# Softmax on all partitions by one matmul with ones, and a later place for batch 2's last mix, in an eight-core AdaLN/FFN kernel

### What does this kernel compute?

```python
def reference(x, cond, ...):                      # x 32x128x2048, cond 32x128
    h = gelu(cond @ W0 + b0); h = gelu(h @ W1 + b1)
    att = softmax(h @ W2 + b2)                    # 32 x 8
    agg_w = einsum('bk,koi->boi', att, weight)    # a 128x128 mixing matrix for each batch
    agg_b = att @ bias_k                          # 32 x 128
    y = einsum('boi,bih->boh', agg_w, x) + agg_b[:, :, None]
    base = y @ W_base.T + b_base
    wts = sparsemax(y @ W_router.T + b_router)    # 8 experts
    hid = einsum('bsd,edr->bser', y, lora_A)
    return x + base + einsum('bser,bse,ero->bso', hid, wts, lora_B)
```

### Which lines change?

The last layer of the attention network (128 hidden values to 8 logits) was a matmul with the 4 batches on partitions; the softmax ran on 4 partitions, a transpose brought it to 8, a diagonal was formed, and a matmul with ones spread it to 128 partitions, another forming agg_b. Now VectorE multiplies the hidden values with W2 on all partitions (128 x 32 terms), one matmul with ones behind chunk 6 sums them, so that all partitions hold all logits, and the softmax runs there. agg_b is formed by VectorE from a transposed copy of bias_k (`bk_t`, 128 x 8, loaded element by element). The small steps stand at other chunks, the steps of split-ahead in the second block are 3 to 2 at one place, and the mix of batch 2 in the last block moves from behind chunk 7 of batch 3 to behind batch 3's lora products. VectorE splits batch 3's sum before it finishes batch 2.

```diff
@@ -65,9 +65,9 @@
 CP_END = CP_B0 + 2
 
 
-PE_HIDDEN1, PE_HIDDEN2, PE_LOGITS, PE_TRANSPOSE, PE_SPREAD = 2, 3, 4, 7, 9
+PE_HIDDEN1, PE_HIDDEN2, PE_LOGITS = 2, 3, 6
 ACT_GELU1, ACT_GELU2, ACT_EXP = 5, 6, 8
-DVE_MAX, DVE_NORM, DVE_DIAGONAL, DVE_COPIES = 7, 8, 9, 10
+DVE_LAST_LAYER, DVE_MAX, DVE_NORM = 6, 8, 9
 PROD_HOME = 6
 
 
@@ -76,10 +76,10 @@
 LORA_SPLIT, LORA_REST = 3, 6
 
 
-AHEAD = [None, [3, 3, 4, 3, 3, 3, 4, 5], [5, 5, 5, 5, 5, 5, 5, 5], [5, 5, 5, 5, 5, 5, 5, 5]]
+AHEAD = [None, [3, 3, 4, 3, 2, 3, 4, 5], [5, 5, 5, 5, 5, 5, 5, 5], [5, 5, 5, 5, 5, 5, 5, 5]]
 
 PACK_AFTER, SMALL_AFTER, KERN_AFTER = 2, 4, 7
-LORA_AFTER, BIAS_AFTER = 10, 12
+BK_AFTER, LORA_AFTER, BIAS_AFTER = 9, 10, 12
 RES_AFTER = [14, 15, 22, 29, 39]
 BIAS_AT = 7
 EARLY_CHUNKS = 3
@@ -91,7 +91,7 @@
 
 LAST_MIX_AT = {(0, 4): 0, (0, 7): 1, (0, 10): 2, (0, 13): 3}
 OWN_LORA_AT = {(1, 3): 0, (2, 3): 1, (3, 3): 2}
-OWN_MIX_AT = {(1, 7): 0, (2, 7): 1, (3, 7): 2}
+OWN_MIX_AT = {(1, 7): 0, (2, 7): 1}
 
 
 def build(nc, x_t, x_rows, w_tiles, lora_b, b_base, b_router, weight, bias_k, b2, cond_pack, out):
@@ -137,12 +137,12 @@
         ones_r = sb("ones_r", [P, P], F32R)
         pack = sb("pack", [P, CP_END])
         hid = sb("hid", [P, 2, BATCH])
-        lg = sb("lg", [BATCH, KERN])
-        lgs = sb("lgs", [BATCH, 2])
-        b2_bc = sb("b2_bc", [BATCH, KERN])
-        att_t = sb("att_t", [KERN, BATCH])
-        att_d = sb("att_d", [KERN, BATCH, KERN])
-        bk = sb("bk", [KERN, CH])
+
+        terms = sb("terms", [P, BATCH, KERN])
+        lg = sb("lg", [P, BATCH, KERN])
+        lgs = sb("lgs", [P, 2, BATCH])
+        b2_bc = sb("b2_bc", [P, KERN])
+        bk_t = sb("bk_t", [CH, KERN])
         att_bc = sb("att_bc", [P, BATCH * KERN])
         mixb = sb("mixb", [P, BATCH])
         brt_bc = sb("brt_bc", [P, EXP])
@@ -185,6 +185,7 @@
         bias_in = sem("bias_in")
         pack_in = sem("pack_in")
         small_in = sem("small_in")
+        bk_in = sem("bk_in")
         kern_in = sem("kern_in")
         zeroed = sem("zeroed")
         ones_set = sem("ones_set")
@@ -297,8 +298,7 @@
                 if u == PACK_AFTER:
                     sp.dma_start(pack[:, :], cond_pack).then_inc(pack_in, 16)
                 if u == SMALL_AFTER:
-                    sp.dma_start(b2_bc[:, :], b2.partition_broadcast(BATCH)).then_inc(small_in, 16)
-                    sp.dma_start(bk[:, :], bias_k).then_inc(small_in, 16)
+                    sp.dma_start(b2_bc[:, :], b2.partition_broadcast(P)).then_inc(small_in, 16)
                     sp.dma_start(brt_bc[:, :], b_router.partition_broadcast(P)).then_inc(small_in, 16)
                 if u == KERN_AFTER:
                     sp.dma_start(kern[:, :, :], weight).then_inc(kern_in, 16)
@@ -306,6 +306,8 @@
                 load_pair(i)
                 if i == LORA_AFTER:
                     sp.dma_start(b_raw[:, :], lora_b).then_inc(lora_in, 16)
+                if i == BK_AFTER:
+                    sp.dma_start(bk_t[:, :], bias_k.rearrange("k c -> c k"), allow_slow_non_contiguous=True).then_inc(bk_in, 16)
                 if i == BIAS_AFTER:
                     sp.dma_start(bias_bc[:, :], b_base.partition_broadcast(P)).then_inc(bias_in, 16)
                 if i in RES_AFTER:
@@ -382,7 +384,7 @@
 
             def products(k):
                 if k == 0:
-                    act.wait_ge(soft_step, 7)
+                    act.wait_ge(att_dve, 3)
                     act.wait_ge(kern_in, 16)
                 for b in range(BATCH):
                     nc.scalar.activation(product(k)[:, b * CH:(b + 1) * CH], kern[:, k, :], ACT.Copy,
@@ -394,8 +396,8 @@
                 if u == ACT_GELU2:
                     gelu(1)
                 if u == ACT_EXP:
-                    act.wait_ge(att_dve, 1)
-                    nc.scalar.activation(lg[:, :], lg[:, :], ACT.Exp).then_inc(att_act, 1)
+                    act.wait_ge(att_dve, 2)
+                    nc.scalar.activation(lg[:, :, :], lg[:, :, :], ACT.Exp).then_inc(att_act, 1)
                 if 1 <= u < SINGLES:
                     hi_x(u)
                 hi_w(u)
@@ -482,37 +484,43 @@
                 w = WIDTH[LAST]
                 minus(u_lo[:, b, 0:w], ps[:, LAST % 2, b, 0:w], u_hi[:, b, 0:w]).then_inc(u_split, 1)
 
+            def last_layer():
+
+                dve.wait_ge(pack_in, 16)
+                dve.wait_ge(att_act, 2)
+                nc.vector.tensor_tensor(out=terms[:, :, :], in0=pack[:, CP_W2:CP_B0].unsqueeze(1).broadcast_to([P, BATCH, KERN]),
+                                        in1=hid[:, 1, :].unsqueeze(2).broadcast_to([P, BATCH, KERN]), op=ALU.mult).then_inc(att_dve, 1)
+
+            def spread(rows):
+                return rows.unsqueeze(2).broadcast_to([P, BATCH, KERN])
+
             def soft_max():
                 dve.wait_ge(att_mm, 3)
-                dve.wait_ge(small_in, 48)
-                nc.vector.tensor_tensor(out=lg[:, :], in0=ps[0:BATCH, 1, 0, 0:KERN], in1=b2_bc[:, :], op=ALU.add)\
-                  .then_inc(soft_step, 1)
+                dve.wait_ge(small_in, 32)
+                nc.vector.tensor_tensor(out=lg[:, :, :], in0=ps[:, 1, 0, 0:BATCH * KERN].rearrange("p (b k) -> p b k", k=KERN),
+                                        in1=b2_bc[:, :].unsqueeze(1).broadcast_to([P, BATCH, KERN]), op=ALU.add).then_inc(soft_step, 1)
                 dve.wait_ge(soft_step, 1)
-                nc.vector.reduce_max(lgs[:, 0:1], lg[:, :], AX.X).then_inc(soft_step, 1)
+                nc.vector.reduce_max(lgs[:, 0, :], lg[:, :, :], AX.X).then_inc(soft_step, 1)
                 dve.wait_ge(soft_step, 2)
-                nc.vector.tensor_scalar(lg[:, :], lg[:, :], lgs[:, 0:1], None, ALU.subtract).then_inc(att_dve, 1)
+                nc.vector.tensor_tensor(out=lg[:, :, :], in0=lg[:, :, :], in1=spread(lgs[:, 0, :]), op=ALU.subtract).then_inc(att_dve, 1)
 
             def soft_norm():
                 dve.wait_ge(att_act, 3)
-                nc.vector.reduce_sum(lgs[:, 0:1], lg[:, :], AX.X).then_inc(soft_step, 1)
+                nc.vector.reduce_sum(lgs[:, 0, :], lg[:, :, :], AX.X).then_inc(soft_step, 1)
                 dve.wait_ge(soft_step, 3)
-                nc.vector.reciprocal(lgs[:, 1:2], lgs[:, 0:1]).then_inc(soft_step, 1)
+                nc.vector.reciprocal(lgs[:, 1, :], lgs[:, 0, :]).then_inc(soft_step, 1)
                 dve.wait_ge(soft_step, 4)
-                nc.vector.tensor_scalar(lg[:, :], lg[:, :], lgs[:, 1:2], None, ALU.mult).then_inc(att_dve, 1)
-
-            def att_diagonal():
-                dve.wait_ge(att_mm, 4)
-                nc.vector.tensor_copy(att_t[:, :], ps[0:KERN, 1, 0, 0:BATCH]).then_inc(soft_step, 1)
+                nc.vector.tensor_tensor(out=att_bc[:, :].rearrange("p (b k) -> p b k", k=KERN), in0=lg[:, :, :],
+                                        in1=spread(lgs[:, 1, :]), op=ALU.mult).then_inc(att_dve, 1)
+
+            def mix_bias():
+
+                dve.wait_ge(att_dve, 3)
+                dve.wait_ge(bk_in, 16)
+                nc.vector.tensor_tensor(out=terms[:, :, :], in0=att_bc[:, :].rearrange("p (b k) -> p b k", k=KERN),
+                                        in1=bk_t[:, :].unsqueeze(1).broadcast_to([P, BATCH, KERN]), op=ALU.mult).then_inc(soft_step, 1)
                 dve.wait_ge(soft_step, 5)
-                dve.wait_ge(consts, CONSTS)
-                nc.vector.tensor_tensor(out=att_d[:, :, :], in0=att_t[:, :].unsqueeze(2).broadcast_to([KERN, BATCH, KERN]),
-                                        in1=ident[0:KERN, 0:KERN].unsqueeze(1).broadcast_to([KERN, BATCH, KERN]),
-                                        op=ALU.mult).then_inc(att_dve, 1)
-
-            def att_copies():
-                dve.wait_ge(att_mm, 5)
-                nc.vector.tensor_copy(att_bc[:, :], ps[:, 1, 0, 0:BATCH * KERN]).then_inc(soft_step, 1)
-                nc.vector.tensor_copy(mixb[:, :], ps[:, 1, 1, 0:BATCH]).then_inc(soft_step, 1)
+                nc.vector.reduce_sum(mixb[:, :], terms[:, :, :], AX.X).then_inc(soft_step, 1)
 
             def sum_kernels():
 
@@ -546,6 +554,7 @@
                     dve.wait_ge(route_step, stage[0])
 
                 dve.wait_ge(wsum_ready, 1)
+                dve.wait_ge(soft_step, 6)
                 for b in range(BATCH):
                     dve.wait_ge(low_done, b + 1)
                     step(nc.vector.scalar_tensor_tensor(out=low[:, b, :], in0=wsum_bc[:, 0, 0:RT], scalar=mixb[:, b:b + 1],
@@ -622,14 +631,12 @@
                     raw, hi, _ = x_item(0)
                     dve.wait_ge(x_in[0], 16)
                     nc.vector.tensor_copy(hi, raw).then_inc(x_first, 1)
+                if u == DVE_LAST_LAYER:
+                    last_layer()
                 if u == DVE_MAX:
                     soft_max()
                 if u == DVE_NORM:
                     soft_norm()
-                if u == DVE_DIAGONAL:
-                    att_diagonal()
-                if u == DVE_COPIES:
-                    att_copies()
```

(27 more changed lines are left out.)

### What did one profiled run look like?

How to read it: one execution, slowest core, us unless ns; L and a number is a source line. 1 busy time by engine, 2 the same in 40 slices (tenths; PEclk the granted TensorE clock), 3 DMA queues, 4 the chain that set the end, 5 groups by cost and what they waited for, 6 DMA issues and landing times.

```text
span 225.8 us, 2771 instructions; the slowest of 8 cores (224.4 to 225.8 us)
## 1 busy us (share of the span) xinstructions
PE 220.3 (98%) x1109; PEld 195.8 (87%) x1109; DVE 149.4 (66%) x197; ACT 69.9 (31%) x106; POOL 18.9 (8%) x20
## 2 busy tenths in 40 slices
PE   8899999999999999999999999999999999999993
PEld 6698889888888888888888888899999999999992
DVE  4368989968999986999757237175673509990101
ACT  3467566999101233150113111060121105000000
POOL 0010004200000330000070000000500000400000
PEclk9999999999999999999999999999999999999999
DMA  6999999980299635447343225541442325040000
GB/s 115 279 312 285 316 308 336 323 260 20 28 217 317 208 122 147 113 139 223 66 146 116 73 70 118 162 127 52 135 119 59 112 63 160 15 142 29 29 32 30
DMA packets 17509, 33.43 MB, mean 148 GB/s; under 512 B 1488, under 2 KB 10840, under 8 KB 17240
## 3 DMA queue, kind: packets, MB, share of 16 engines
q1 hardware_dynamic: 15768, 30.49, 46.6%
q10 hardware_dynamic: 1728, 2.75, 3.6%
HBM read 29.05 MB, written 4.19 MB: 147 GB/s over the span
## 4 chain that ended last, share of the span: by engine, by line
PE 94%; DMA 3%; SPq 1%; ACT 0%; issue 0%; DVE 0%
PE ps L702 31%; PE ps L704 30%; PE ps L703 30%; DMA res<-in_w_tiles 3%; PE ps L716 2%; SPq L271 0%; ACT w_hi L341 0%; DVE res L614 0%; ACT u_hi L341 0%; PE ps L805 0%; PE ps L833 0%; SPq L293 0%; PE ps L836 0%; PE ps L772 0%; PE ps L773 0%
## 5 line engine op out<-in xcount | busy, mean ns | idle before, releaser
L702 PE MATMUL ps<-w_hi,x_hi 128*128 128x512 f32 (+3 forms) x308 | 111.1, 361 | 0.1
L704 PE MATMUL ps<-w_hi,x_lo 128*128 128x512 f32 (+3 forms) x308 | 110.3, 358 | 0.0
L703 PE MATMUL ps<-w_lo,x_hi 128*128 128x512 f32 (+3 forms) x308 | 110.0, 357 | 0.0
L702 PEld LDWEIGHTS ps<-w_hi,x_hi 128*128 128x128 f32 x308 | 57.8, 188 | 6.3 <-issue 0.4
L704 PEld LDWEIGHTS ps<-w_hi,x_lo 128*128 128x128 f32 x308 | 57.8, 188 | 6.3
L703 PEld LDWEIGHTS ps<-w_lo,x_hi 128*128 128x128 f32 x308 | 57.8, 188 | 6.0
L341 ACT ACTIVATE w_hi<-w_raw 128x1024 fp32r<-128x1024 f32 (+3 forms) x33 | 30.2, 931 | 70.7 <-DMA w_raw<-in_w_tiles 46.2
L466 DVE TENSOR_TENSOR acc<-acc,w_raw 128x1024 f32<-128x1024 f32 (+3 forms) x29 | 30.8, 1061 | 15.6 <-DMA w_raw<-in_w_tiles 15.4
L439 DVE TENSOR_TENSOR w_lo<-w_raw,w_hi 128x1024 fp32r<-128x1024 f32 (+3 forms) x33 | 35.0, 1060 | 0.8 <-ACT w_hi L341 0.8
L335 POOL PARTITION_ALL_REDUCE wsum_bc<-wsum x5 | 17.7, 3549 | 164.9 <-DVE wsum L472 164.9
L439 DVE TENSOR_TENSOR u_lo<-ps,u_hi 128x1024 fp32r<-128x1024 f32 (+3 forms) x12 | 10.6, 911 | 24.7 <-ACT u_hi L341 24.7
(11 more groups left out here) (95 smaller groups left out, 123.5 us busy)
## 6 DMA issues: line engine op xcount, KB each, us to landing
w_raw<-in_w_tiles SPq DMA_DIRECT2D x14, 512.0 KB, 9.7
w_raw<-in_w_tiles SPq DMA_DIRECT2D x7, 384.0 KB, 3.9
x_raw<-in_x_t SPq DMA_DIRECT2D x5, 512.0 KB, 15.0
w_raw<-in_w_tiles SPq DMA_DIRECT2D x5, 456.0 KB, 13.9
w_raw<-in_w_tiles SPq DMA_DIRECT2D x7, 320.0 KB, 3.6
res<-in_x_rows SPq DMA_DIRECT2D x2, 1024.0 KB, 9.5
out<-res ACTq DMA_DIRECT2D x8, 256.0 KB, 2.9
x_raw<-in_x_t SPq DMA_DIRECT2D x6, 256.0 KB, 6.9
```

The costliest lines, as they stand in the source:

```text
L702: mm(dst, a_hi, m_hi, start=start, stop=False)
L703: mm(dst, a_hi, m_lo, start=False, stop=False)
L704: return mm(dst, a_lo, m_hi, start=False, stop=stop)
```

### What were the times without the change?

| | |
|---|---|
| time, median of 3 runs | 227.92 us (227.74 to 228.09) |
| the profiled execution's own time | 227.62 us |
| its span, slowest core (all: 224.4 to 225.8) | 225.8 us |
| TensorE matmul busy | 220.3 us, 98% |
| VectorE / ScalarE / GpSimd busy | 149.4 / 69.9 / 18.9 us |
| share of TensorE in the chain that ended last | 94% |
| idle of TensorE named in the view of waits | 1.0 us before the first warm-up matmul, 0.9 us at chunk 1 |
| spacing of 320-column products in the last block | 0.147 us |
| spacing of 456-column products in the first block | 0.205 us |
| DMA from 15 to 47 us | about 0.9 busy or more, some 300 GB/s |

### What did the forecast say?

TensorE, busy for 98% of the span, was taken to set the end. The front's 0.5 us and the end's 0.25 us sum to 0.75 us less, forecast 227.15 us, range 226.6 to 227.9.

### Did it help?

Run time went up by 0.65%.

The changed kernel takes 229.95 us (median of 20 executions, 227.08 to 231.26) against 227.76 us of the kernel before beside it: a ratio of 1.0065 with a 95% interval of 1.0039 to 1.0092. It is slower, although most of its cores are faster.

What follows compares the result with a forecast made beforehand.

Steps and rivals of the forecast that it cites:

- TensorE's shorter queue: TensorE, busy 98% of the span, sets the end; each microsecond off its queue counts unless something it waits for comes later.
- The 0.1 us for the terms: Before chunk 6, 0.2 us of new terms on VectorE stand ahead of the split of x and push it by 0.1.
- The price of the front: Transpose and spreading matmuls out (1.05 us), new matmul in (0.45), split pushed by 0.1: 0.5 us less.
- The price of the end: Batch 2's three mix products fit into TensorE's waiting after the last lora product: 0.4 us sooner, 0.25 after the 0.15 deduction.
- The give-back: Batch 2's finish and store fall just ahead of the last ones on VectorE and the DMA queues: 0.15 us off the gain.
- The sum: Front 0.5 plus end 0.25 gives 0.75 us less, stated as 227.15 us.
- The strongest way to the slow side: Loading bias_k in 1024 pieces holds up VectorE and later loads by over 3 us: about 228.6 us; chance of slower 0.09.

### Why the prediction missed

**The main cause.** The change loads the 8 values of b2 to 128 partitions instead of 4, and the load stands on SyncE's queue ahead of those for chunks 5 to 7 of the first block, in a stretch in which the queue moves some 300 GB/s. Done alone on the kernel before, this one load made it 1.5% slower (231.60 us against 227.91, interval 1.0119 to 1.0184) and again 2.0%; taken out of the changed kernel, it left 227.79 us, a ratio of 0.9988 (0.9959 to 1.0016). On the kernel before it is the shared address that hurts: 128 more pieces of the same size from different addresses at the same place gave a ratio of 1.0002 (0.9980 to 1.0024). In the changed kernel the x and weights for chunks 5 to 7 come late on some cores, by 3 to 4 us on the slowest; TensorE stood for 2.0 and 1.8 us there, and then its granted clock was 0.50 for about 3 us. A core whose mean clock is 0.993 or less ends at 226.1 to 229.1 us, the others of the changed kernel at 223.9 in the median. One in five cores is hit (31 of 160), so 17 of 20 executions have at least one, and the slowest core is the metric. The Trainium skill (TensorE: Matmul & The Clock Gate, Part 1: The HAM clock gate) puts it as "the default state is throttled, and activity releases the throttle"; the trace of this core agrees, with 0.50 behind the waits and 1.00 ahead of them and from 33 us on.

**That TensorE's shorter queue would be time gained as long as nothing it waits for comes later.** The sentence was right and its condition was not kept. The prediction pushed VectorE's split for chunk 6 by 0.1 us, for VectorE's new terms; on the average of the cores of one profiled execution it began 1.0 us later (22.36 us for 21.36), because ScalarE's split, which waits for the loads, began at 20.85 us for 19.62, and TensorE's wait before chunk 6 rose from 0.12 to 1.24 us. This step failed. The 0.1 us for the terms was no mistake: with the changed kernel's small loads narrow again, VectorE's split began at 21.46 us.

**The price of the front, 0.5 us less.** Behind chunk 6 it was 0.85 us: 25.31 us from chunk 6 to the second block for 26.16. The transpose and the spreading pair cost 0.30 and 0.76 us, as estimated (0.3 and 0.75); the new matmul cost 0.23 us and not 0.45. With b2 loaded narrowly the wait before chunk 6 was 0.37 us on average for 0.12 before; but it was 0.41 us in the kernel before with only its end changed, so that difference is within what one profiled execution and another differ by.

**The price of the end, 0.4 us less, 0.15 given back.** The last product starts 0.45 us sooner, counted from the second block (172.04 us for 172.49), and on the kernel before, moving batch 2's last mix alone took the median span from 225.1 to 224.7 us and the time to 227.41 from 227.91 (0.9960 to 1.0009). The give-back was larger than 0.15 in some executions: in the changed kernel with narrow loads, 4.0 to 4.6 us passed from the last product's start to the end of the span, for 3.4 to 3.8 before. The order of the last two stores alone does not explain it, since the changed kernel has the same order and took 3.4 to 3.9 us there; the cause is open. (The sum has a slip: 227.92 less 0.75 is 227.17, not 227.15. It changes nothing.)

**The strongest way to the slow side, bias_k in 1024 pieces of 4 bytes.** The right kind of danger at the wrong load. bias_k is issued at 23.6 to 28.1 us, on every core behind the start of chunk 6; with it in 128 pieces the kernel was as slow (231.01 us, ratio 1.0122). The load of b2, 4 KB on 128 partitions, had no price in the prediction at all, and neither had a fall of the clock. The range therefore ended at 227.9 where 229.95 was measured.

**What the change is worth without that load's harm.** With b2 stored 128 times in HBM and loaded at the same place, 227.88 us against 228.15, ratio 1.0004 (0.9972 to 1.0036): even then the 1.3 us that TensorE saves are not seen in the time. Four of the eleven executions still have a core at the low clock (4 of 88 cores) and took 228.68 to 230.04 us; the median of the other seven is 227.38 us. Of the rest of the 1.3 us some goes into the waits before chunk 6, 1.22 us on average; no run divides it further.

### What carries over to other kernels?

Price a new small load by its place in a full queue and by how many partitions read the same bytes, not by its size; if a row has to be on all partitions, store it so in HBM, which took the time back to that of the kernel before here (ratio 1.0004). Loading it where nothing urgent stands behind it may do as well; the run for that, with the load on ScalarE's queue, was made only at a mean clock of about 0.87 (247.24 us beside 247.43) and settles nothing. Where TensorE lives on loads that come just in time, read the view of cores and the waits of all eight, not of one: a core that waits may lose its clock as well, and with eight cores a chance of one in five for each hits five executions in six (1 - 0.8^8 = 0.83; 17 of 20 were measured).

### What did the runs show of the hardware?

128 pieces of 32 bytes from the same address, one load among full-rate traffic, moved ScalarE's first split of x for chunk 6 from 20.3 us at the latest to 23.3 and 23.6, in one profiled execution each, while 128 pieces from different addresses left it at 20.5 and 20.6. The kernel before already had one such load (the router's bias, read by 128 partitions); it was a second one that was measured, and no run took the first away. The Trainium skill (DMA: Bandwidth & Descriptors, Why small descriptors are slow (HBM only)) names a fixed overhead for each packet of a small descriptor; in the kernel before, what 128 of them add is too small to be seen in the time (ratio 1.0002, 0.9980 to 1.0024), so the overhead alone does not explain the loss there. Why reading one address is slow, no trace here shows.

After the waits the clock stood at its lower level for about 3 us (0.50 in 27 to 30 us, 0.94 in the next 3) and cost 1.6 us, nearly as much as one of the waits that came before it. Not every wait does that: of the same execution, core 7 waited 1.93 us before chunk 6 and its mean clock was 0.992, core 4 waited 1.86 us and kept 1.000.
